# One load per image with an on-chip split for the patch product, and expert rows transposed in fp32 and split where PSUM is emptied

**Profiler page.** The page is one execution under the profiler, slowest core; times in us unless marked ns, Lnnn a source line. Parts: engine busy times, 40 slices in busy tenths (PEclk is TensorE's granted clock), DMA queues, the critical chain, the costliest instruction groups (busy, mean ns, idle before and its releaser), DMA issues. The chain is left out here.

```text
span 1780.4 us, 38716 instructions
## 1 busy us (share of the span) xinstructions
PE 1600.2 (90%) x9318; PEld 1360.2 (76%) x9319; DVE 954.8 (54%) x3525; ACT 801.1 (45%) x2131; POOL 661.3 (37%) x953
## 2 busy tenths in 40 slices
PE   3768489969999999995499999999979999999997
PEld 3657443665666666664499999999969999999997
DVE  1132301233446556453566666666657777777776
ACT  0122212224455555551277777777733443443442
POOL 2346300000555555555333333333334444443441
PEclk9868755556668778785699999999989999999999
DMA  9999500562334444342132332322233333333332
GB/s 170 186 218 208 136 0 0 141 190 67 128 123 152 139 141 153 129 145 87 47 89 88 88 88 88 88 88 88 84 90 98 106 101 102 106 99 103 104 99 62
DMA packets 212082, 196.87 MB, mean 111 GB/s; under 512 B 28382, under 2 KB 204428, under 8 KB 212044
## 3 DMA queue, kind: packets, MB, share of 16 engines
q1 hardware_dynamic: 169420, 141.57, 30.3%
q0 software_dynamic: 19712, 38.30, 7.1%
q10 hardware_dynamic: 22912, 16.55, 4.1%
HBM read 110.05 MB, written 86.27 MB: 110 GB/s over the span
## 5 line engine op out<-in xcount | busy, mean ns | idle before, releaser
L1594 POOL DMA_INDIRECT yy<-ys,sluc x180 | 189.8, 1054 | 79.6 <-issue 43.0
L923 POOL DMA_INDIRECT xs<-x2r,slu x180 | 177.2, 984 | 57.8 <-issue 57.8
L1618 ACT ACTIVATE sgs<-ps_g 128x512 f32<-128x512 f32 x135 | 80.8, 598 | 261.0 <-PE ps_u L38 261.0
L1293 POOL TENSOR_TENSOR xs<-xt,xs 128x64 fp32r<-128x64 f32 x188 | 61.3, 326 | 283.3 <-ACT xs L1346 283.3
L1723 PE MATMUL ps_d<-sdn,ph 128*128 128x384 f32 x540 | 157.5, 359 | 1.8 <-DVE oo L1681 1.8
L38 PE MATMUL ps_gu<-gu_a_hi,xc 128*128 x376 | 142.9, 380 | 0.0
L1725 PE MATMUL ps_d<-sdn,pl 128*128 128x192 f32 x540 | 135.5, 251 | 0.0
L453 PE MATMUL ps_img<-tokw,img 96*98 96x192 f32 x512 | 110.1, 383 | 26.5 <-DMA img<-in_x 26.5
L453 PEld LDWEIGHTS ps_img<-tokw,img 96*98 96x98 f32 x512 | 102.4, 264 | 35.0 <-DMA img<-in_x 25.0
L38 PE MATMUL ps_xT<-ident_r,xs 128*128 128x128 f32 x564 | 100.3, 287 | 29.4 <-POOL xs L1294 20.3
L1663 DVE TENSOR_TENSOR pm<-sgs,ps_u 128x512 f32<-128x512 f32 x135 | 92.8, 687 | 61.7 <-ACT sgs L1618 60.2
(11 more groups left out here) (288 smaller groups left out, 4906.6 us busy)
## 6 DMA issues: line engine op xcount, KB each, us to landing
xt<-xs SPq DMA_DIRECT2D x188, 96.0 KB
ys<-y SPq DMA_DIRECT2D x188, 96.0 KB, 1.6
img<-in_x SPq DMA_DIRECT2D x48, 196.0 KB
img<-in_x SPq DMA_DIRECT2D x48, 189.0 KB
h<-hbuf SPq DMA_DIRECT2D x45, 192.0 KB, 2.7
kqvo<-kqvo SPq DMA_DIRECT2D x45, 192.0 KB
h<-h2s SPq DMA_DIRECT2D x45, 192.0 KB, 2.8
h2c<-h SPq DMA_DIRECT2D x45, 192.0 KB, 2.4
```

Source lines behind the costliest of these rows:

```text
L923: nc.gpsimd.indirect_dma_start(scratch["xs"], bass.IndirectOffsetOnAxis(ap=slu[b][:, j:j + 1], axis=0), x2r[b][:, j // 2, :], None).then_i ...
L1293: eng.tensor_tensor(split[:, D:2 * P], whole[:, DA:D], lead[:, DA:D], ALU.subtract)
L1594: nc.gpsimd.indirect_dma_start(yy[b][:, j, :], None, scratch["ys"], bass.IndirectOffsetOnAxis(ap=slu[b][:, j:j + 1], axis=0)).then_inc(s_y ...
L1618: nc.scalar.activation(sg[m][:, :], ps_g[m][:, :], ACT.Silu).then_inc(s_sg, 1)
```

**Timings so far.**

- median of 3 runs: 1760.18 us (1756.5 to 1761.75)
- span of the profiled execution: 1780.4 us
- TensorE matmul busy: 1600.2 us, 90%
- TensorE weight loads busy: 1360.2 us, 76%
- VectorE busy: 954.8 us, 54%
- ScalarE busy: 801.1 us, 45%
- GpSimd busy: 661.3 us, 37%
- DMA moved: 196.87 MB, mean 111 GB/s

**Reference program.**

```python
# patches: B=16 images of 3 x 224 x 224, W is 768 x 192
out = jnp.einsum('bnp,pd->bnd', patches, W) + b
out = jnp.concatenate([cls_tok, out], axis=1) + pos_embed
...
# routed experts: E=8, D=H=192, two experts per token
g = jax.nn.silu(jnp.einsum('bsd,edh->bseh', x, w_gate))
u = jnp.einsum('bsd,edh->bseh', x, w_up)
expert_out = jnp.einsum('bseh,ehd->bsed', g * u, w_down)
routed = jnp.einsum('bse,bsed->bsd', dense_g, expert_out)
```

**Modification.** In `prepare` each image is loaded once, into 48 partitions; four images lie in two buffers, at partition 0 or 64. ScalarE writes the lead of the image into 48 partitions of an fp32r buffer and VectorE the rest into the other 48 (16 between them are cleared by GpSimd at the start). The patch weights are loaded into the two buffers of the weight pieces, split the same way ahead of the first piece, and kept where the down weights will lie; the down weights are therefore the last two pieces, taken after the last patch product. Sixteen fp32r matmuls of 384 columns replace eight fp32 ones of 192 for each half, and VectorE adds two bands of PSUM instead of one. `ps_emb` has one buffer instead of two.

In `experts` TensorE transposes the fp32 rows themselves, two transposes for a tile instead of three products with the identity, for input and hidden rows alike; ScalarE then writes the lead from PSUM and VectorE the rest from PSUM. GpSimd has no part in it any more, and the order of the work within a step is changed on ScalarE, VectorE and TensorE.

The diff, cut to its core (semaphore counts and the renaming of buffers are left out):

```diff
-        img = [sb(f"img{n}", [96, SIDE, SIDE * PX]) for n in range(4)]
-        tokw = sb("tokw", [96, 8, D])
+        img = [sb(f"img{n}", [KP, SIDE, SIDE * PX]) for n in range(2)]
+        split = [sb(f"split{n}", [KP, SIDE, SIDE * PX], F32R) for n in range(2)]
+        tokw = [t[0:KP, :].rearrange("p (j n) -> p j n", j=8) for t in (W["dn_a"], W["dn_b"])]
...
-        ps_img = [pb(f"ps_img{n}", [P, 512]) for n in range(2)]
+        ps_img = [pb(f"ps_img{n}", [P, 2, 512]) for n in range(2)]
         ps_tT = [pb(f"ps_tT{n}", [P, 512]) for n in range(2)]
-        ps_emb = [pb(f"ps_emb{n}", [P, 2, 512]) for n in range(2)]
+        ps_emb = pb("ps_emb", [P, 2, 512])
...
-        pieces.append(([(lambda r: r[:, :].rearrange("p (e n) -> p e n", e=NE), wd[0:DA, :, :])],
-                       halves("dn_a"), None))
-        pieces.append(([(lambda r, q=q: r[q:q + DB, :].rearrange("p (e n) -> p e n", e=NE), wd[DA:D, :, :]) for q in (0, 64)],
-                       halves("dn_b"), None))
...
+        pieces.append(([(lambda r: r[:, :].rearrange("p (e n) -> p e n", e=NE), wd[0:DA, :, :])],
+                       halves("dn_a"), None))
+        pieces.append(([(lambda r, q=q: r[q:q + DB, :].rearrange("p (e n) -> p e n", e=NE), wd[DA:D, :, :]) for q in (0, 64)],
+                       halves("dn_b"), None))
+        raw_count = [[96, 96]]
...
+            sp.wait_ge(s_rawz, 2)
             for s in range(2):
-                for c in range(3):
-                    q = (3 * s + c) * PX
-                    sp.dma_start(tokw[q:q + PX, :, :], tokw_v[s, c]).then_inc(s_tokw, 16)
+                for q in (0, 64):
+                    for c in range(3):
+                        sp.dma_start(tokraw[s][q + c * PX:q + (c + 1) * PX, :, :], tokw_v[s, c]).then_inc(s_raw[s], 16)
...
-                    sp.wait_ge(s_pmm, done2(c - 4))
-                for s in range(2):
-                    for ch in range(3):
-                        q = (3 * s + ch) * PX
-                        src = I["x"][bass.ds(c, 1), ch, :, :].rearrange("b (n i) w -> (b i) n w", i=PX)
-                        n = SIDE * PX - 8 * s
-                        sp.dma_start(img[b][q:q + PX, :, 0:n], src[:, :, 8 * s:8 * s + n]).then_inc(s_img[b], 16)
+                    sp.wait_ge(s_ilo, done2(c - 4))
+                for ch in range(3):
+                    q = 64 * (b % 2) + ch * PX
+                    src = I["x"][bass.ds(c, 1), ch, :, :].rearrange("b (n i) w -> (b i) n w", i=PX)
+                    sp.dma_start(img[b // 2][q:q + PX, :, :], src).then_inc(s_img[b], 16)
...
+            for n in range(2):
+                nc.gpsimd.memset(raw[n][32:64, :], 0.0).then_inc(s_rawz, 1)
+            for n in range(2):
+                nc.gpsimd.memset(split[n][32:64, :, :].bitcast(F32), 0.0).then_inc(s_splz, 1)
+            pool.wait_ge(s_rawz, 2)
+            pool.wait_ge(s_splz, 2)
...
+            for n in range(2):
+                act.wait_ge(s_raw[n], 96)
+                nc.scalar.activation(tokw[n][:, :, 0:D], tokraw[n][0:KP, :, :], ACT.Copy).then_inc(s_tokh, 1)
+            act.wait_ge(s_tok, 2)
...
+            def image_lead(c, b, r):
+                act.wait_ge(s_img[b], 48 * r + 48)
+                act.wait_ge(s_pmm, free2(c))
+                if isinstance(c, int) and c == 0:
+                    act.wait_ge(s_splz, 2)
+                nc.scalar.activation(split[b % 2][half(b), :, :], img[b // 2][half(b), :, :], ACT.Copy).then_inc(s_ihi, 1)
...
-            pipeline(act, B, 2, [(4, store_text), (1, basin_columns), (1, store_patches), (2, squares), (0, leads)], peel=len(pieces) // 2)
-            lead(len(pieces) - 1)
+                act.dma_start(dst, tstage[b % 2][:, :, :]).then_inc(s_tout[b % 2], 16)
+            pipeline(act, B, 4, [(0, image_lead), (4, store_text), (1, basin_columns), (2, store_patches), (2, squares), (0, leads)], peel=2)
+            act.wait_ge(s_pmm, done2(B - 1))
+            for n in range(len(pieces) - 2, len(pieces)):
+                lead(n)
...
+            for n in range(2):
+                dve.wait_ge(s_tokh, n + 1)
+                nc.vector.tensor_tensor(tokw[n][:, :, D:2 * D], tokraw[n][0:KP, :, :], tokw[n][:, :, 0:D].bitcast(F32), ALU.subtract).then_inc(s_tok, 1)
...
+            def image_rest(c, b, r):
+                dve.wait_ge(s_ihi, done2(c))
+                nc.vector.tensor_tensor(split[b % 2][half(b + 1), :, :], img[b // 2][half(b), :, :],
+                                        split[b % 2][half(b), :, :].bitcast(F32), ALU.subtract).then_inc(s_ilo, 1)
+            def add_position(c, b, r):
                 dve.wait_ge(s_pmm, done2(c))
-                dve.wait_ge(s_pout[b], 16 * r + 16)
-                nc.vector.tensor_tensor(pstage[b][:, :, :], ps_img[b][0:98, 0:2 * D].rearrange("p (g d) -> p g d", g=2),
-                                        posb[:, :, :], ALU.add).then_inc(s_pst, 1)
+                dve.wait_ge(s_pout[b % 2], 16 * twice(b, r) + 16)
+                nc.vector.tensor_tensor(pstage[b % 2][:, :, :], ps_img[b % 2][0:98, :, 0:D], posb[:, :, :], ALU.add).then_inc(s_psa, 1)
+            def add_rest(c, b, r):
+                dve.wait_ge(s_psa, done2(c))
+                nc.vector.tensor_tensor(pstage[b % 2][:, :, :], ps_img[b % 2][0:98, :, D:2 * D], pstage[b % 2][:, :, :], ALU.add).then_inc(s_pst, 1)
...
-            pipeline(dve, B, 2, [(3, stage_text), (0, stage_patches), (0, rests), (2, mean_square)], peel=len(pieces) // 2)
-            rest(len(pieces) - 1)
+            pipeline(dve, B, 4, [(0, image_rest), (3, stage_text), (1, add_position), (2, mean_square), (0, rests), (1, add_rest)], peel=2)
+            for n in range(len(pieces) - 2, len(pieces)):
+                rest(n)
...
-                pe.wait_ge(s_img[b], 96 * r + 96)
+                pe.wait_ge(s_ilo, done2(c))
                 pe.wait_ge(s_pst, free2(c))
                 for g in range(2):
-                    for j in range(8):
-                        px = img[b][:, 7 * g:7 * g + 7, :].rearrange("p n (w j) -> p n w j", j=PX)[:, :, :, j]
-                        last = nc.tensor.matmul(ps_img[b % 2][0:98, g * D:(g + 1) * D], px, tokw[:, j, :],
-                                                start=j == 0, stop=j == 7)
+                    for j in range(PX):
+                        px = split[b % 2][:, 7 * g:7 * g + 7, :].rearrange("p n (w j) -> p n w j", j=PX)[:, :, :, j]
+                        last = nc.tensor.matmul(ps_img[b % 2][0:98, g, 0:2 * D], px, tokw[j // 8][:, j % 8, :],
+                                                start=j == 0, stop=j == PX - 1)
...
-                pe.wait_ge(s_tst, free2(c))
+                pe.wait_ge(s_tst, done2(c - 1))
...
-            pipeline(pe, B, 4, [(0, patches), (0, projection), (1, basin_transposes), (2, embed)])
+            pipeline(pe, B, 4, [(0, projection), (0, patches), (1, basin_transposes), (2, embed)])
...
-        ident_r = sb("ident_r", [P, P], F32R)
...
-        xs2 = pair("xs2", [P, 2 * D], F32R)
         xc = pair("xc", [P, 3, P], F32R)
         sg = pair("sg", [P, HE])
         hm = pair("hm", [P, HE])
-        hs2 = pair("hs2", [P, 2 * HE], F32R)
...
-        def rest(eng, split, whole):
-            lead = split[:, 0:D].bitcast(F32)
-            eng.tensor_tensor(split[:, D:2 * P], whole[:, DA:D], lead[:, DA:D], ALU.subtract)
-            return eng.tensor_tensor(split[:, 2 * P:2 * D], whole[:, 0:DA], lead[:, 0:DA], ALU.subtract)
+        def lead(split, ps):
+            return nc.scalar.activation(split[:, 0:2, :].rearrange("p a n -> p (a n)"), ps[:, 0:2 * P], ACT.Copy)
+        def rest(split, ps):
+            whole = split[:, :, :].bitcast(F32)
+            nc.vector.tensor_tensor(split[:, 2, :], ps[:, 0:P], whole[:, 0, :], ALU.subtract)
+            return nc.vector.tensor_tensor(split[0:DB, 1, :], ps[DB:P, P:2 * P], whole[DB:P, 1, :], ALU.subtract)
...
-            pool.sem_inc(s_xl, TURN)
-            def x_rest(t, b, r):
-                pool.wait_ge(s_xh, tile_done(t))
-                rest(nc.gpsimd, xs2[b % 2], xt[b]).then_inc(s_xl, 1)
-            pipeline(pool, NTILE, TURN, [(0, x_rest)])
...
-                    sp.wait_ge(s_xl, tile_done(t - TURN))
+                    sp.wait_ge(s_xT, tile_done(t - TURN))
...
-                act.wait_ge(s_x_in[b], 16 * r + 16)
-                act.wait_ge(s_xT, tile_done(t - 2))
-                nc.scalar.activation(xs2[b % 2][:, 0:D], xt[b][:, :], ACT.Copy).then_inc(s_xh, 1)
+                act.wait_ge(s_xT, tile_done(t))
+                act.wait_ge(s_gu, tile_done(t - 2))
+                lead(xc[b % 2], ps_xT[b % 2]).then_inc(s_xh, 1)
...
-                act.wait_ge(s_hm, tile_done(t))
-                act.wait_ge(s_hT, tile_done(t - 2))
-                nc.scalar.activation(hs2[b % 2][:, 0:HE], hm[b % 2][:, :], ACT.Copy).then_inc(s_hh, 1)
-            def h_copy(t, b, r):
                 act.wait_ge(s_hT, tile_done(t))
                 act.wait_ge(s_yp, tile_done(t - 2))
```

(155 more changed lines are left out.)

**Outcome.** The edit cost 4.3% of the run time.

The changed kernel takes 1830.7 us (median of 4 runs, 1829.9 to 1847.6) against 1758.3 us for the kernel before in the same comparison: a ratio of 1.0432, 95% interval 1.036 to 1.0505. It is slower, and outside the range that was forecast.

The account below looks back on a forecast made before the run. It took TensorE's pace to bound the experts and DMA to bound prepare. Savings of 38 (transposes), 23 (waiting) and 22 us (prepare) sum to 83 us, so about 1677 us, range 1635 to 1722.

Parts of the forecast that it names:

- prepare was bound by its transfers: Prepare stage: its DMA sets the pace, with a share of 1.15 busy in the window.
- 9 MB fewer: Prepare stage: the change takes 9 of its roughly 40 MB of loads away.
- some 22 would be saved: Prepare stage: of about 198 us, 22 us saved, despite added image passes and a later start.
- 3.6 us of VectorE an image: Prepare stage: each image now passes VectorE, at about 3.6 us for 3136 elements.
- the way to the other side: Prepare: load, lead, rest and product chained with two buffers, 40 us longer; with the VectorE limit 1830 us; slower 0.04.
- its other half: Experts: two PSUM reads in sequence make VectorE limit a tile at 2.4 us, 30 us more; slower 0.04 overall.
- 0.20 us a tile or 38 us: Experts on TensorE: four fp32 transposes cost 0.44 us where six identity products took 0.64; 38 us less for 188 tiles.
- the same number of passes in the patches: Prepare stage: TensorE has the same passes as before.
- Another 23 us: Experts: 0.12 us a tile of waiting and restart around the copy and split goes away, 23 us more saved.

**Why the prediction was wrong.**

**The main cause of the measured outcome.** The change put ScalarE and VectorE between an image's load and its product and left TensorE's text work of the step behind that product. ScalarE does its text work of a step ahead of the next image's lead. So a lead of 2.8 us, a rest of 3.4 us, 32 matmuls of 7.7 us and 2.6 us of transposes, embedding and squares followed one another for each of 16 images, 16.7 us in the step that was read and 16.4 to 18.9 us in the others from the third image on, and prepare grew from 197.8 to 307.2 us. With nothing changed but TensorE's order, the text work ahead of the product, prepare ended at 210.9 us and the kernel took 1744.9 us, 1.4% less than before. The order accounts for nearly all of it: from the first product to the last embedding it was 173.6 us before, 268.4 us after and 173.8 us with the order turned. The other 14.6 us are a later first product, 38.8 us for 24.2. With the old prepare stage and the changed experts the kernel took 1719.6 us. Doubling the 2.8 us lead made the stage 44.6 us longer, 16 times 2.8 us, though ScalarE was busy for under a third of it.

**The step that failed.** The prediction said that prepare was bound by its transfers, that 9 MB fewer would save time, and that of 198 us some 22 would be saved. It was 109 us longer. That the transfers had bound the stage before is read from the trace, not shown by a run: their share was 1.15 in a window, and TensorE waited 26.5 us for images. The share fell to 0.49. With the order turned the stage was still 13 us longer than before, so the saving of 22 us did not come on the net even then. The prediction carried each added pass as busy time (3.6 us of VectorE an image was foreseen, 3.42 measured) and did not lay the new stages along the engines' orders, although those stood in the diff. That the split of one image would run beside the product of another, which the 22 us take for granted, was not so. It had a chain of load, lead, rest and product as the way to the other side, at 40 us; without TensorE's text work and the squares, which close the chain. A step of 16.7 us times 16 is 267 us, so that story had the kind right and the size wrong by 69 us. The time it named, 1830 us, agrees with the measured one by accident, since its other half, VectorE limiting an expert tile to 2.4 us, did not come: a tile took 2.04 us.

The Trainium skill (Trainium Architecture — The Big Picture, Inside one NeuronCore) says that each engine has its own instruction stream and that they meet only through semaphores. The trace agrees: ScalarE's lead for the next image needed nothing from the text work, and stood behind it in ScalarE's stream while that waited 11.7 us for TensorE's transposes.

**What was right.** Six products with the identity took 0.64 us of a tile, and four fp32 transposes start 0.11 us apart, so that 0.20 us a tile or 38 us were to come off in the experts. They took 0.36 us where 0.44 was counted. The traces give 38.8 us less for the stage, and the run with the old prepare stage gave 45 us in all. That 38.8 is so near 38 is in part luck, as it is the net of a gain that was larger and a loss that was not foreseen. TensorE has the same number of passes in the patches: 512 records before and after.

**The term that was too large.** Another 23 us were expected in the experts, 0.12 us a tile, from waiting that the new order would remove. On the net none came. The waits of the kernel before were smaller than that: TensorE waited for the copy of the input columns at one tile in four and in all for 9.1 us (us in total, times, longest), and for GpSimd's split for 2.0 us.

```profile
PE ps_xT L38 <- DVE xc L1419: 9.1, 36, 0.3
```

Those waits went. The time between the second gate matmuls of successive tiles, in sets of four tiles, which is one turn of the loop, was 2.01, 2.26, 2.01, 2.64 us before and is 1.75, 1.76, 1.78, 2.86 us after (medians). The plain step lost 0.26 us, about what the transposes give (0.64 less 0.36), and the wait of 0.25 us at one tile is gone; the step at the turn of the loop grew by 0.2 us and ate that. There TensorE waits for nothing that the profile shows (0.55 us, "issue"; 23.1 us over the stage):

```profile
1102.01 0.33 PE L1482 MATMUL ps_xT<-ident,xt 128*128 128x128 f32 x1 [0.55 <-issue]
```

What fills that gap on TensorE's sequencer was not tried.

**What to carry to other kernels.**

When a change puts a new engine between a load and its use, write out one step of every engine's order and follow it around: if an engine's next item waits for something that stands behind the present one on another engine, the step is the sum of the passes, however idle the engines are. The remedy cost one line here, the independent work ahead of the long product. Low busy shares on all engines and a fallen DMA share are the sign of it, and a pass doubled on an idle engine is a test: here 2.8 us more an image made the stage 44.6 us longer.

**What the runs showed of the hardware.**

TensorE's granted clock was lower where it had been kept waiting. After 9.1 us without work it ran the first matmuls of an image's product at a granted clock of 0.50, 1.2 GHz, and the later ones at 1.00, 2.4 GHz: 8 matmuls of 384 columns took 2.88 us, then 1.59 us. The 32 matmuls of an image took 7.9 us in the mean of 16, where those before took 6.9 us, and 5.8 us in the eight images that ran at 2.4 GHz throughout. So some 1 us of the longer step of an image goes with the clock, an estimate from these means. Windows of the changed kernel (start and end, us, busy us and count of TensorE's matmuls, its weight loads, VectorE, ScalarE and GpSimd, granted clock, DMA share, GB/s):

```profile
133.70:136.40 2.70, 2.67 (x8) 2.38 (x9) 1.86 (x5) 0.00 (x0) 0.00 (x0) 0.50 0.58 103
...
138.60:141.40 2.80, 2.80 (x17) 2.80 (x17) 0.00 (x0) 0.00 (x0) 0.00 (x0) 1.00 0.14 14
```

GpSimd's power of four values per partition took 1.04 us (median) before and 3.43 us after, where in nine of 16 images it begins within VectorE's subtraction of two SBUF operands. It ended about 0.9 us behind that subtraction, as if it had begun only then:

```profile
164.37 3.42 DVE L455 TENSOR_TENSOR split<-img,split 48x3136 fp32r<-48x3136 f32 x1 [2.06 <-ACT split L369]
165.27 3.42 POOL L322 TENSOR_TENSOR rinv<-msq,neghalf 128x4 f32<-128x4 f32 x1
...
168.85 1.39 DVE L478 SCALAR_TENSOR_TENSOR tstage<-ps_emb,rinv,normw 128x192 f32<-128x192 f32 x4 [1.07 <-POOL rinv L322]
```

The Trainium skill (SBUF — State Buffer, SBUF: two separate sides) states that VectorE, with two SBUF inputs against a GpSimd instruction that reads SBUF, and GpSimd share a port pair, that whichever starts first holds it for its whole instruction, and that the other blocks fully. The trace agrees where VectorE was first: 3.4 us in place of 1.0. Where GpSimd was first it does not: the subtraction that began 0.06 us later took 3.43 us, no longer than the others.

```profile
130.18 1.04 POOL L322 TENSOR_TENSOR rinv<-msq,neghalf 128x4 f32<-128x4 f32 x1
130.24 3.43 DVE L455 TENSOR_TENSOR split<-img,split 48x3136 fp32r<-48x3136 f32 x1 [0.44 <-ACT split L369]
```

In the changed kernel the product hid the longer power; it does not make the loss. With ScalarE's pass over each image written twice the power took 1.01 to 1.06 us in every image, and the stage was the longest of all.

The tokens stage, whose code is the same in all of them, took 404.5 us in the trace of the kernel before, 383.2 us in that of the changed one and 381.5 us with the old prepare stage, at granted clocks of 0.74, 0.79 and 0.80. With ScalarE's pass over each image written twice it took 391.2 us (0.77), with TensorE's order turned 398.7 us (0.76), and with the split a step ahead 398.8 us. What sets it was not tried. A span of one profiled execution can mislead by 20 us here; the timed medians cannot be read off it.
